# Carried keys before scores in a chunked attention stage

**Trace summary.** One profiled execution on the slowest core, in us unless ns is written; L12 is line 12 of the kernel. 1 busy time (PEld: TensorE's weight loads), 2 busy tenths in 40 slices (PEclk: granted clock), 3 DMA queues, 4 the chain that ended last, 5 costly groups with the idle time before them and its releaser, 6 DMA issues. The chain is left out here.

```text
span 3297.1 us, 111228 instructions
## 1 busy us (share of the span) xinstructions
PE 2762.9 (84%) x43138; PEld 2165.6 (66%) x43139; DVE 1279.4 (39%) x3629; ACT 986.3 (30%) x1940; POOL 1225.8 (37%) x1315
## 2 busy tenths in 40 slices
PE   5787744878787787878786999979999999999996
PEld 3555533766666666666675777757777777777775
DVE  3655533444444444444443444432222222222221
ACT  3666531323332322222323334311221121212221
POOL 4444345433333334333341333333333333333332
PEclk9989875878787877778787988889999999999998
DMA  2333342222222222222223323311211112111212
GB/s 49 108 96 97 103 127 49 72 72 71 71 68 71 79 64 64 64 65 66 70 72 111 101 80 100 95 36 32 33 32 32 33 33 33 32 33 32 33 32 75
DMA packets 266009, 213.31 MB, mean 65 GB/s; under 512 B 168444, under 2 KB 245713, under 8 KB 261283
## 3 DMA queue, kind: packets, MB, share of 16 engines
q1 hardware_dynamic: 230114, 165.92, 16.8%
q0 software_dynamic: 35584, 42.43, 8.5%
HBM read 124.52 MB, written 87.95 MB: 64 GB/s over the span
## 5 line engine op out<-in xcount | busy, mean ns | idle before, releaser
L1948 PE MATMUL pD<-W,hT 114*128 x1620 | 374.6, 381 | 6.3 <-DVE hT L2004 6.3
L1948 PEld LDWEIGHTS pD<-W,hT 114*128 114x128 f32 x1620 | 309.5, 191 | 68.1 <-issue 6.5
L1931 PE MATMUL pH<-W,xT 128*128 x1080 | 334.0, 452 | 1.3 <-ACT xT L2031 1.3
L1931 PE MATMUL pV<-W,xT 128*128 x1080 | 332.1, 450 | 0.0
L2036 ACT ACTIVATE sl<-pH 128x682 f32<-128x682 f32 x135 | 99.8, 739 | 616.9 <-PE pH L1931 616.9
L1394 ACT ACTIVATE Ps<-pS,nm 128x224 f32<-128x224 f32 (+7 forms) x512 | 161.6, 378 | 346.5 <-DVE nm L1250 346.4
L1931 PEld LDWEIGHTS pH<-W,xT 128*128 128x128 f32 x1080 | 205.7, 191 | 88.8 <-issue 3.6
L1931 PEld LDWEIGHTS pV<-W,xT 128*128 128x128 f32 x1080 | 194.6, 190 | 78.4
L1900 POOL DMA_INDIRECT sum_scratch<-y,sidx x135 | 214.3, 1588 | 70.8 <-issue 70.8
L1414 ACT ACTIVATE PT<-pT 128x512 f32<-128x512 f32 (+1 forms) x194 | 115.3, 594 | 390.1 <-PE pT L1158 390.1
L1126 PE MATMUL pS<-KS,QH 32*32 32x32 f32 (+7 forms) x4096 | 201.1, 315 | 11.6 <-issue 10.1
(11 more groups left out here) (265 smaller groups left out, 5137.1 us busy)
## 6 DMA issues: line engine op xcount, KB each, us to landing
Fs<-heads_scratch SPq DMA_DIRECT2D x18, 1536.0 KB, 6.7
heads_scratch<-FT SPq DMA_DIRECT2D x16, 1536.0 KB, 5.1
W<-in_w SPq DMA_DIRECT2D x16, 684.0 KB
Fw<-heads_scratch SPq DMA_DIRECT2D x19, 512.0 KB, 4.9
xt_scratch<-NPs SPq DMA_DIRECT2D x72, 128.0 KB, 2.7
lane_M<-xt_scratch SPq DMA_DIRECT2D x18, 512.0 KB, 4.6
hres<-h_scratch SPq DMA_DIRECT2D x34, 256.0 KB, 4.2
bx_scratch<-lane_X SPq DMA_DIRECT2D x17, 512.0 KB, 3.1
```

The lines of the kernel that those rows point to most:

```text
L1931: last = mm(bank[:, i, 0:HH], xT[:, c, :], W12[:, DS(e, 1), c, m, i * HH:(i + 1) * HH].rearrange("p o n -> p (o n)"), start=(c == 0), stop ...
L1948: last = mm(pD[:, 0:D], hT[:, t, :], W3[:, DS(e, 1), t, :].rearrange("p o n -> p (o n)"), start=(t == 0), stop=(t == NHT - 1))
```

**Starting point.**

- median of 3 runs: 3309.93 us
- the profiled execution, its own time: 3298.78 us
- its span: 3297.1 us
- TensorE matmuls busy: 2762.9 us (84%)
- VectorE busy: 1279.4 us (39%)
- ScalarE busy: 986.3 us (30%)
- GpSimd busy: 1225.8 us (37%)
- granted TensorE clock, mean: 0.878

**Reference program.**

```python
C = jnp.einsum('bhtd,bhsd->bhts', w, w) * beta[:, :, None, :]
L = jnp.where(tri_s, C, 0.0) + jnp.eye(T, dtype=x.dtype)
Rhs = jnp.where(tri_s, jnp.einsum('bhtd,bhjd->bhtj', w, k), 0.0)
A = jax.scipy.linalg.solve_triangular(L, Rhs, lower=True, unit_diagonal=True)
tri = jnp.tril(jnp.ones((T, T), bool))
qw = jnp.where(tri, jnp.einsum('bhid,bhtd->bhit', q, w), 0.0)
S = jnp.einsum('bhid,bhjd->bhij', q, k) - jnp.einsum('bhit,bhtj->bhij', qw, beta[..., None] * A)
G = jnp.cumsum(g, axis=-1)
logits = S * scale + (G[..., :, None] - G[..., None, :])
logits = jnp.where(tri, logits, -1e+30)
P = jax.nn.softmax(logits, axis=-1)
o = jnp.einsum('bhij,bhjd->bhid', P, v)
```

**Change tried.** In each chunk with carried keys TensorE computes them ahead of the scores, and ScalarE copies them ahead of the exponentials. The waits that stood only before the scores stand before the keys too, and GpSimd's copy of the chunk's own keys waits for the second half of the scores of two chunks ago, which is now the last reader of that buffer.

```diff
@@ own_keys_of, GpSimd
-                if c == 1:
-                    after(pool, it, score[1], e - 2)
-                else:
-                    after(pool, it, keys, 7 * ((e - 2) // NCH) + (e - 2) % NCH)
+                after(pool, it, score[1], e - 2)
                 gate(pool, pool_passed)
@@ keys_of, TensorE
                 w = CH * (c + 1)
+                after(pe, it, hat, e)
+                after(pe, it, own_keys, e)
+                after(pe, it, moved, 7 * n + c - 1)
+                gate(pe, pe_passed)
@@ the loop, TensorE
-                    scores(it, j)
                     if c < NCH - 1:
                         keys_of(it, j)
+                    scores(it, j)
@@ the loop, ScalarE
+                    if c < NCH - 1:
+                        move_keys(it, j)
                     weigh(it, j, 0)
                     weigh(it, j, 1)
-                    if c < NCH - 1:
-                        move_keys(it, j)
```

**Estimate beforehand.** The prediction took TensorE's own issue to bound the stage: no gain from the earlier copy, 2 us of lost cover and at most 7 us of added instructions, less offsets, taken as 4 us net; 3314 us, range 3292 to 3338.

**After the run.** The edit cost 1.6% of the run time.

The changed kernel takes 3356.82 us (median of 4 runs, 3349.88 to 3366.51); the kernel before, run beside it, 3305.97 us. The ratio is 1.0155, 95% interval 1.0124 to 1.0187. The time lies outside the range of the prediction, whose likeliest case was no change.

What follows compares the result with a forecast made beforehand.

Steps and rivals of the forecast that it cites:

- likeliest case: Whole kernel: time within 0.3% of the kernel before, chance 0.46.
- TensorE's own issue bounds the stage: Attention stage: TensorE hardly waits for other engines; issue stops it, 1.47 us inside one chunk's carried-key products.
- the hats on VectorE: Attention stage: the one releaser on another engine that TensorE waits for, 17.2 us in 1100 us.
- the earlier copy of the carried keys gains nothing: ScalarE's copy ended at 1051.42, before the next chunk's products began with the solve at 1052.44; gain nil.
- the transposes lose their cover: Without key products between scores and transposes, the transposes wait about 0.4 us for the exponentials.
- the solve's old wait for the hats absorbs it: The solve's 0.32 us wait absorbs most; 0.07 us left in chunks 3 and 4, 2 us; 13 if nothing absorbed.
- the waits and the increment add at most 7 us: Three waits and an increment before the keys: 448 TensorE queue instructions at 15 ns, at most 7 us.
- the 250 instructions: Estimated count between the two issue gaps around one chunk, used to price an instruction at 15 ns.
- The rival named on the other side: ScalarE and VectorE work during scores, removing 17.2 us of hats waits and some issue time: 3290 us; over 0.3% faster 0.22.

Runs made afterwards that it cites:

- by 242: The changed kernel with 242 unread increments ahead of the loop, block ends 14 instructions later: 3346.54 us against 3331.78, ratio 1.0050.

**Why the prediction was wrong.**

The prediction was no change, 3314 us (3292 to 3338), and the kernel took 3356.82 us, 51 us more than before. The main cause is where TensorE's code blocks end. The trace shows TensorE getting its code in blocks of 256 instructions (16 KB), and by its times a block that it runs through in under some 4 us ends in a stall; the change adds 28 instructions to a loop body of 8829, and the stalls land in places where less can run beside them. A loop body of two sequences grew from 153.6 to 162.7 us: 5.0 us more in which TensorE's matmuls stood idle, 4.8 of it right behind a fetch of code, and 4.1 us more for the same products at a lower granted clock (0.79 for 0.81). That the place of the block ends is behind it is shown by three runs. The old order with nothing but those added waits took 1.0139 times the kernel before, where the change took 1.0155. The kernel before with its loop untouched and only the block ends moved 28 instructions earlier took 1.0075 times its own time (25 us). The changed kernel with its block ends moved 14 later fell from 1.0155 to 1.0050, its order and all its instructions kept.

- That TensorE's own issue bounds the stage, with few waits for other engines: right, 159 of its 212 us of idle time in seven bodies are put down to issue. But it named the hats on VectorE as the one other engine that TensorE waits for, at 17.2 us in 1100 us, and passed over the transposes' wait for ScalarE's copy, 35.2 us in the same stretch. And it did not ask what an issue gap is: a loop body of 153.6 us held 36 fetches of code and 21 us of idle time right behind them.
- That the earlier copy of the carried keys gains nothing, since it was not late: not contradicted by the trace, where no chunk became more than 0.54 us shorter, but no run changed ScalarE's order alone.
- That the transposes lose their cover, and that the solve's old wait for the hats absorbs it, 0.07 us left in each of chunks 3 and 4: right, mechanism and size. The transposes' new wait for the exponentials is 7.8 us in 1100 us (19 times, 0.4 us each), the wait for the hats fell from 17.2 to 6.9 us, and from grams to solve chunk 3 takes 0.02 us more and chunk 4 0.14 us more.
- That the waits and the increment add at most 7 us, at some 15 ns for an instruction: this is the step that failed. The added waits and increments alone, in the old order, cost 1.4%, 42 us. The prediction priced the instructions by their number (448; the trace has 224) and took the kernel's gaps as something that would swallow short additions, though the 250 instructions that it counted from gap to gap were nearly the 256 of a block. Their number costs little: with two more between the last score product and the first key product, the distance of the two went from 0.134 to 0.143 us (median of 98 chunks). What costs is that they shift every block end behind them: at the seam between the two sequences of a body it moved from behind the hats and the first transposes to two products short of the end of the hats, and the way from hats to second transposes took 5.78 us for 2.96 in one body, 5.6 for 3.3 on average.
- The prediction has no term for the clock. TensorE's matmuls in seven bodies were busy 892 us for 863, with the granted clock at its lower level, 1.2 GHz, for 473 us for 416.
- The rival named on the other side, a shorter chain at 3290 us, did not come: the waits for the hats shrank by 10.3 us in 1100 us, and the transposes' new wait for the exponentials took 7.8 us of it back.

By the Trainium skill, page "Runtime: NRT & Kernel Launch", section "Instruction fetch mechanics", a taken branch whose target is outside the blocks at hand forces a fetch before the engine can go on. The trace agrees: at the head of a loop body of the kernel before, TensorE starts nothing for 2.6 to 3.4 us, until 1.4 to 1.5 us after such a fetch has landed.

What stays open is, first, the share of the order itself. With the same number of instructions the two orders differ by 1.0155 to 1.0139, less than their intervals; with 128 instructions ahead of the loop the new order is 21 us faster. In the new order chunks 2, 11 and 14 of the 16 in a body became 1.0 to 1.4 us longer and stay 0.75 to 1.3 us longer when the block ends are moved; since the order also moves the products themselves against the block ends within a chunk, no run here separates the two. No run put the block ends back at every place at once, so the last 0.5% isn't divided either. Open is, second, the clock. At the seam it fell while TensorE stood in the moved stall, and the untouched loop with its block ends moved by 28 also ran more of its products at the lower level (443 us of seven bodies for 416, in another set of runs), but no run changed the clock alone, so how much of the 4.1 us a body follows from the stalls isn't shown. And the two cases that tell most, the block ends moved by 28 and by 242, were timed in another set of runs than the change, against a kernel before of 3331.78 us for 3305.97, so their ratios, not their microseconds, stand beside it.

**What to carry to other kernels.**

Where TensorE runs long unrolled streams of small products, look in the trace for gaps put down to issue that are 256 instructions apart, and for the instruction fetches beside them: where they stand, part of the stage's time is waiting for code (21 of 153.6 us here), and an edit that adds an instruction moves the stalls behind it. Compare two orders there only at several shifts of the code (some idle instructions ahead of the loop), since one shift alone moved an unchanged loop by more than the change under study. What may gain there is fewer and larger instructions, or block ends placed where the other engines have work; no run here tried either for a gain.

**What the runs showed that was not expected.**

- From one fetch of 16 KB to the end of the next stall it is about 4 us of TensorE's time (1.5 us from the entry of a block to the fetch, 1 us to land, 1.4 us until TensorE goes on). Where the 256 instructions between took less, gaps of 0.3 to 3.6 us stand at fixed places of every loop body.
- 128 increments of a semaphore that nobody reads, executed once ahead of the loop, cost an unchanged loop over 60 us in eight bodies; the increments themselves took 18 us, 0.14 us each. The two instructions added between long rows of products cost under 0.01 us a chunk where no block end fell.
- Sets of runs differ, the last two of them on two chips: the same kernel before took 3305.97, 3328.24 and 3331.78 us (medians) in the three, a spread half as large as the effect.
